# Attention 0 and 3: the scores of a group of four sequences, two row tiles at a time, half 1 ahead of half 0

**Trace summary.** The page is one execution under the profiler, slowest core; times in us unless marked ns, Lnnn a source line. Parts: engine busy times, 40 slices in busy tenths (PEclk is TensorE's granted clock), DMA queues, the critical chain, the costliest instruction groups (busy, mean ns, idle before and its releaser), DMA issues.

```text
span 1425.3 us, 22433 instructions
## 1 busy us (share of the span) xinstructions
PE 1183.6 (83%) x9446; PEld 933.5 (65%) x9446; DVE 744.1 (52%) x1461; ACT 391.4 (27%) x601; POOL 232.8 (16%) x186
## 2 busy tenths in 40 slices
PE   7799979676778889999999994699889994299990
PEld 2688846564545556878787882677667763288880
DVE  4577747847565464323536355688857764011102
ACT  2465633303112111412222130212146651011110
POOL 1100012333311110000000002243410111400005
PEclk9999989877789999999999997799979995599995
DMA  8000040000000000000000001000000000588733
GB/s 279 1 2 2 2 167 16 1 0 0 1 0 0 0 1 0 2 1 1 2 0 2 1 2 37 0 1 1 1 1 1 2 2 26 211 327 307 286 142 89
DMA packets 19390, 68.48 MB, mean 48 GB/s; under 512 B 5161, under 2 KB 11910, under 8 KB 13666
## 3 DMA queue, kind: packets, MB, share of 16 engines
q1 hardware_dynamic: 14802, 61.60, 11.7%
q0 software_dynamic: 4496, 5.54, 1.3%
HBM read 59.10 MB, written 8.00 MB: 47 GB/s over the span
## 4 chain that ended last, share of the span: by engine, by line
PE 68%; DVE 18%; issue 5%; POOL 5%; ACT 2%; DMA 1%; DVEq 0%; POOLq 0%; ACTq 0%; SPq 0%
PE ps L813 11%; PE ps L803 6%; PE ps L1199 6%; PE ps L1309 5%; PE ps L1302 5%; PE ps L1095 5%; PE ps L1184 3%; PE ps L895 3%; PE ps L1061 2%; PE ps L1149 2%; PE ps L827 2%; PE ps L1250 2%; PE ps L1161 2%; DVE stats L1635 2%; PE ps L1171 2%
## 5 line engine op out<-in xcount | busy, mean ns | idle before, releaser
L679 POOL TENSOR_TENSOR var_eps<-moments,c_eps 92x4 f32<-92x4 f32 x32 | 10.5, 327 | 852.2 <-DVE mean L1642 852.1
L1199 PE MATMUL ps<-work,w2a 128*128 128x368 f32 x256 | 80.1, 473 | 3.6 <-issue 3.6
L1651 DVE TENSOR_TENSOR h<-h,ps 92x1024 f32<-92x1024 f32 x20 | 24.3, 1217 | 101.9 <-PE ps L1098 44.8
L1095 PE MATMUL ps<-wf,work 128*92 128x256 f32 x256 | 65.8, 416 | 6.0 <-DVE work L1985 6.0
L1199 PEld LDWEIGHTS ps<-work,w2a 128*128 128x128 f32 x256 | 48.3, 190 | 33.8 <-issue 4.2
L1583 ACT ACTIVATE work<-ps 128x512 f32<-128x512 f32 x38 | 22.7, 597 | 162.7 <-PE ps L1302 162.7
L1095 PEld LDWEIGHTS ps<-wf,work 128*92 128x92 f32 x256 | 43.4, 174 | 27.0 <-DVE work L1985 7.2
L1061 PE MATMUL ps<-xT,wf 128*128 128x368 f32 x144 | 57.1, 550 | 0.0
L1383 ACT ACTIVATE work<-work 92x736 f32<-92x736 f32 x64 | 52.3, 819 | 16.5 <-DVE work L1730 16.4
L1250 PE MATMUL ps<-wf,work 128*92 128x256 f32 x192 | 51.4, 413 | 6.2 <-DVE h L2077 5.4
L2168 DVE COPY work<-ps 128x256 f32<-128x256 f32 x19 | 8.1, 425 | 91.3 <-PE ps L1293 91.3
(11 more groups left out here) (313 smaller groups left out, 2778.0 us busy)
## 6 DMA issues: line engine op xcount, KB each, us to landing
w2a<-in_W SPq DMA_DIRECT2D x20, 1024.0 KB, 7.1
w<-in_W SPq DMA_DIRECT2D x10, 1024.0 KB, 7.3
wf<-in_W SPq DMA_DIRECT2D x8, 1024.0 KB, 7.3
w2a<-in_w2a SPq DMA_DIRECT2D x1, 4096.0 KB, 12.0
w2a<-in_w SPq DMA_DIRECT2D x2, 1280.0 KB, 5.0
sorted_x<-zrow SPq DMA_DIRECT2D x19, 128.0 KB, 2.8
work<-sorted_x SPq DMA_DIRECT2D x19, 128.0 KB, 7.2
sorted_y<-work POOLq DMA_DIRECT2D x19, 128.0 KB, 5.3
```

The lines of the kernel that those rows point to most:

```text
L1095: pe.matmul(o_, f1_h[:, e, c], wf1_w2[:, e, :], start=(e == 0), stop=False)
L1199: last = pe.matmul(pb[:, m, 0:CH], wt[:, j, m * P:(m + 1) * P], a2_uv[:, b, j, :], start=(b == 0 and j == 0), stop=(b == 1 and j == 7))
```

**Old kernel.**

- median of 3 runs: 1423.59 us (1422.08 to 1428.14)
- the profiled execution, its own time: 1426.96 us
- its span: 1425.3 us
- granted TensorE clock, mean: 0.905
- TensorE matmul busy (PE): 1183.6 us, 83%
- TensorE weight load busy (PEld): 933.5 us, 65%
- VectorE busy (DVE): 744.1 us, 52%
- ScalarE busy (ACT): 391.4 us, 27%
- GpSimd busy (POOL): 232.8 us, 16%
- chain of waits that ended last: PE 68%, DVE 18%, issue 5%, POOL 5%

**Computes.**

```python
def _L0_attn_ref(x, ...):             # 16 heads, head 16 wide + a part of 32 that q and k share
    q = jnp.concatenate([q, r], axis=-1)
    k = jnp.concatenate([k, r], axis=-1)
    scores = jnp.einsum('bqhd,bkhd->bhqk', q * scale, k)
    attn = jax.nn.softmax(scores, axis=-1)
    out = jnp.einsum('bhqk,bkhd->bqhd', attn, v).reshape(B, S, H * Dh)
    return out @ Wo + bo

def _L3_attn_ref(x, ...):             # 16 heads of 16, causal
    att = jnp.einsum('bhqd,bhkd->bhqk', q, k) * (1.0 / HEAD_DIM)
    att = jax.nn.softmax(jnp.where(causal, att, -jnp.inf), axis=-1)
    y = jnp.einsum('bhqk,bhkd->bhqd', att, v)
```

**Change tried.** The scores are made in two passes, half 1 first and then half 0. Each pass takes one slot, puts the mask in its two banks, and then alternates between its two row tiles (2 and 3 for half 1, 0 and 1 for half 0); the slot is handed over at the end of the pass. The set of matmuls is the same. The order in which the ring gives slots to the two halves is turned round with it.

```diff
             if s is not None:
-                yield from (("S", s, half) for half in range(2))
+                yield from (("S", s, half) for half in (1, 0))
...
                     c = slice(g * T, (g + 1) * T)
-                    banks = [slots.take(pe, ("S", k, half)) for half in range(2)]
-                    at = lambda i, e, n: banks[i // 2][0:T, i % 2, e * T:(e + n) * T]
-                    for i in range(4):
-                        pe.matmul(at(i, 0, 4), ident16[:], mask16[:, layer // 3, :], start=True,
-                                  stop=True, skip_group_check=True)
-                    for e in range(4 if layer == 0 else 0):
-                        for i in range(4):
-                            rows_ = ar[32 * i:32 * i + 32, e, c]
-                            pe.matmul(at(i, e, 1), rows_, rows_, start=False, stop=True, skip_group_check=True)
-                    for hb in range(2):
-                        for i in range(4):
-                            last = pe.matmul(at(i, 2 * hb, 2), aq[32 * i:32 * i + 32, hb, c],
-                                             ak[32 * i:32 * i + 32, hb, g, :, :], start=False, stop=True,
-                                             skip_group_check=True)
-                            if hb == 1 and i % 2 == 1:
-                                done(last, ("S", k, i // 2))
+                    for half in (1, 0):
+                        pb = slots.take(pe, ("S", k, half))
+                        at = lambda b, e, n: pb[0:T, b, e * T:(e + n) * T]
+                        for b in range(2):
+                            pe.matmul(at(b, 0, 4), ident16[:], mask16[:, layer // 3, :], start=True,
+                                      stop=True, skip_group_check=True)
+                        for e in range(4 if layer == 0 else 0):
+                            for b in range(2):
+                                r0 = 64 * half + 32 * b
+                                rows_ = ar[r0:r0 + 32, e, c]
+                                pe.matmul(at(b, e, 1), rows_, rows_, start=False, stop=True, skip_group_check=True)
+                        for hb in range(2):
+                            for b in range(2):
+                                r0 = 64 * half + 32 * b
+                                last = pe.matmul(at(b, 2 * hb, 2), aq[r0:r0 + 32, hb, c],
+                                                 ak[r0:r0 + 32, hb, g, :, :], start=False, stop=True,
+                                                 skip_group_check=True)
+                        done(last, ("S", k, half))
```

**Forecast.** TensorE was taken to bound both attentions: 17.3 us added in attention 0 and 8.6 us in attention 3, together 26 us, less 0.7 us twice, about +24.5 us, gave 1448 us, between 1438 and 1458.

**Effect.** The kernel now needs 2.2% more time.

The changed kernel takes 1456.45 us (median of four runs, 1451.7 to 1460.24) against 1423.82 us before: the ratio is 1.0223, 95% interval 1.0181 to 1.0265, so the change costs about 32.6 us. The profiled execution has a span of 1457.0 us at a mean granted clock of 0.908, where the span before was 1425.3 us.

The account below looks back on a forecast made before the run.

Parts of the forecast that it names:

- TensorE sets the pace: Both attentions: TensorE is busy 71.75 of 72 us and 46.76 of 47 us, so added score time lengthens the end.
- Two row tiles at once take the doubled streaming time: Scores: 16 matmuls of 184 columns or 32 of 92 take at least 1.25 us, against 0.69 to 0.83 us before.
- the head part in attention 0: Per-head score products of a group in attention 0: +0.56 us, from 0.69 us before to a floor of 1.25 us.
- The sizes: Added score time per group: 0.42 + 0.56 + 0.1 us in attention 0, 0.44 + 0.1 us in attention 3.
- the shared part in attention 0: 32 score matmuls of 92 columns per group in attention 0: +0.42 us, from 0.83 us to a floor of 1.25 us.
- the head part in attention 3: 16 score matmuls of 184 columns per group in attention 3: +0.44 us, from 0.81 us to a floor of 1.25 us.
- the extra round itself: One more change between whole-array masks and row-tiled products per group: some 0.1 to 0.2 us, taken as 0.1 us.
- The sum: Both attentions, 16 groups each: 17.3 us plus 8.6 us, together 26 us; less 0.7 us twice, about +24.5 us.
- The earlier hand-over of half 1 is worth nearly nothing: Softmax on VectorE starts earlier: nearly no gain in steady flow, an estimated 0.7 us back at each attention's end.
- The prediction's rival: Weight loading already limits row tiles, so two match four; earlier hand-over trims idle time: about 1420 us; no chance stated.

**Why the prediction was right, and which step of it was not.**

The forecast was 1448 us, 1438 to 1458; the measured time is 1456.45 us, slower as forecast and near the upper edge.

**The main cause.** The scores of a group are now made in two halves, and the mask product of half 0 stands between the products of the two. A mask has 92 rows and so reaches across row tiles. Row tiles can work ahead of one another, but no product was seen to pass such a mask, so only two row tiles are at work at a time. This is shown by moving the masks (and with them the point at which TensorE asks for the second half's PSUM, where no trace shows it waiting for another engine in the steady flow). Both kernels below keep the order half by half and have PSUM handed out in the order of before. With masks between the halves 1461.57 us were measured (38.2 us over the kernel before, 1423.3 us), and with the masks ahead of both halves 1431.33 us (8.0 us over it). So 30.2 us come with the second mask round and 8.0 us with the order half by half.

The second mask round costs (41.36 - 38.08)/4 = 0.82 us per group in attention 0 and (33.72 - 30.47)/4 = 0.81 us in attention 3, from the time for a chunk of four groups. Some 0.30 us (0.25 us in attention 3) of it is the changeover between whole-array and row-tiled products by itself: with two mask rounds but all four row tiles at work, a chunk in attention 0 took 36.47 instead of 35.26 us. The rest, about 0.5 us per group, is by subtraction the overlap between the halves that the mask cuts off. Over 32 groups this makes 26 us of the 30.2; the other 4 us fall in attention 3 outside the steady flow, where the mean granted clock was lower (0.74 against 0.91 in its first 40 us); that the clock makes them was not tested.

**TensorE sets the pace: right.** In the steady stretch of attention 0 it was busy in 71.75 of 72 us before and 72.00 of 72 after, so each us of added product time shows at the end.

**Two row tiles at once take the doubled streaming time: right for this kernel, for a reason that the prediction lacked.** It gave 1.25 us for the head part in attention 0, and 2 x 0.63 = 1.26 us was measured. But it took the doubling to follow from the order half by half. With all masks ahead, and PSUM handed out as before, the same order cost nothing in attention 3 (a chunk of four groups took 30.47 against 30.43 us) and 0.70 us per group in attention 0, because the second pair of row tiles starts while the first is still at work.

**The sizes: this is the step that failed.** The prediction took as the cost the difference between the time of two row tiles by column count alone, 1.25 us, and the measured time of four. For the shared part in attention 0 and the head part in attention 3 it had +0.42 and +0.44 us per group. Measured were 2 x 0.82 = 1.64 us and 2 x 0.79 = 1.58 us, so the terms were +0.81 and +0.77 us. The trace of the kernel before already held the difference: the first row-tiled part behind a mask contains some 0.2 us of start (0.83 us where 8 x 0.078 = 0.62 us of columns per row tile are to be streamed), and that is paid once per round, so it doubled too. For the extra round itself the prediction put 0.1 us, from a mask row of 0.79 us; in the steady steps the four masks took 0.62 us before and 0.31 + 0.44 us after. With two mask rounds and all four row tiles at work a round measured 0.25 to 0.30 us, most of it in the row-tiled part and not in the masks. The head part in attention 0 was put at +0.56 us, from a row of 0.69 us before; in the steady steps it took 0.62 us, so the term was +0.64 us.

**The sum.** It was 17.3 + 8.6 = 26 us, less 1.4 us, where 32.6 us were measured. The full flow of four groups at a time gives 16 x 1.48 + 16 x 0.77 = 36 us, so the products cost 10 us more than forecast; that the total came near the upper edge and not beyond it is in part luck: with only the forecast 1.4 us given back it would have been 1423.6 + 34.6 = 1458.2 us. Given back were 23.7 - 20.4 = 3.3 us in attention 0, where the kernel before had TensorE waiting for VectorE at the start (42.0 us busy of the 45 us from 55 to 100 us; 45.0 after). In attention 3 nothing was given back: +14.5 us against 12.3. There the first 33 us ran at a mean granted clock of 0.79 before and 0.72 after; that this makes the 2 us was not tested. Outside the two attentions the profiled execution was 3.3 us shorter, for a reason that stays open.

**The earlier hand-over of half 1 is worth nearly nothing: nearly right.** 0.7 us were allowed for each attention; 3.3 us came back in attention 0 and none in attention 3. How much of the 3.3 us is the earlier hand-over, and how much only a slower TensorE that VectorE keeps up with, was not separated. The prediction's rival was that the loading of weights and not streaming limits the row tiles; it would have given about 1420 us and did not happen.

**A cost that was overlooked.** The change also turns round the order in which the ring of PSUM slots serves the two halves. Made alone, that costs 13.6 us (1436.75 us), since TensorE then waits 0.7 us in a step for a slot that VectorE frees. In the changed kernel the wait is gone: VectorE is through with half 1 at 128.95 + 0.92 = 129.87 us, and the products that take its slot begin only at 131.24 us. With the order put back the kernel was no faster (1461.57 us). The costs of the two parts, measured alone, don't add up to that of the change.

**What to carry to other kernels.**

Keep products that use the whole array together, ahead of or behind a run of row-tiled ones: one round of whole-array products in the middle cost here 0.25 to 0.30 us for the changeover and some 0.5 us more in lost overlap, while the order of the row-tiled products themselves cost 0.70 us per group in attention 0 and nothing in attention 3. A duration in a chain that begins behind such a changeover holds its start-up; take it off before the row is scaled. Where buffers go round a ring, look up which later unit gets the slot of each, and which engine frees it, before two units are swapped.

**What the runs showed of the hardware that was not expected.**

- Matmuls on different row tiles start out of program order: head products of one pair of row tiles and shared products of the other start in turns at 121.20, 121.21, 121.35 and 121.36 us, though 8 of the first kind stand ahead of 16 of the second. A run of 4 instructions per row tile is overlapped wholly (8 on two row tiles take 0.79 us in turns and 0.80 us one row tile after the other), one of 12 only in part (2.61 against 1.89 us for a half).
- A changeover from row tiles to the whole array and back costs 0.30 us at full clock in attention 0 (a chunk of four groups took 36.47 instead of 35.26 us) and 0.25 us in attention 3 (31.43 instead of 30.43 us).
- The granted clock fell when one row tile at a time was in work, in the one execution of that kernel: attention 0 ran at 0.64 to 0.67 on the mean over 235 us, switching between 2.4 GHz (1.00 from 109 to 111.4 us) and 1.2 GHz (0.50 from 120 to 123.8 us), although TensorE was recorded as busy 100% of the time; in the same stage of the kernel before and of the changed one it was at 2.4 GHz (1.00) from 55 to 172 us, and in attention 3 the one-tile kernel too had 1.00 from 1200 to 1280 us. The longer products explain 23 us of the 103 us that this stage took over the changed kernel; the clock is what is left for the rest.
